# First two tiles of a macaron layer interleaved, with seven buffers for x in the feed-forward parts

## The chip, the cores and the metric

One Trainium2 chip; the program runs on 8 of its cores, each on its own two sequences. The metric is device time in microseconds (us) of the slowest core, the median over runs.

## What is computed

A macaron layer on x of shape (16, 2048, 1024) in f32: half a feed-forward block (FFN), attention without softmax, half an FFN with the same weights, each on a layer norm of its input and added to it.

```python
x = x + 0.5 * ffn(layernorm(x)); x = x + attn(layernorm(x)); x = x + 0.5 * ffn(layernorm(x))
# ffn: xr, xk = mu * x + (1 - mu) * x_prev   (x_prev: the token before)
#      sigmoid(xr @ W_r.T) * (square(relu(xk @ W_k.T)) @ W_v.T)
# attn: q, k = elu(.) + 1, k gated before; causal (q k^T) v / sum(q * cumsum(k))
```

## The kernel before

A core has 2 x 2048 tokens, cut into 8 tiles of 512 tokens (`TT`), each of four blocks (b = 0 to 3) of 128 tokens. The program runs over 24 positions p: 0 to 7 the first FFN on the 8 tiles, 8 to 15 attention, 16 to 23 the second FFN. `y1s` and `y2s` in HBM carry x between the parts. Every engine's program is written out in order by hand; semaphores join them; there is no scheduler.

For one FFN position TensorE (PE) does three groups of 64 matmuls, each group filling all 8 PSUM banks in turn: K (`pe_wx`, W_k), R and V (`pe_xw`). I write K1 for the K group of tile 1, and so on. A bank is free for the next group once it is read: those of K by ScalarE's relu (L463; its square, L466, makes `kaT`), those of R by ScalarE's tanh (L472), those of V by VectorE's gate (L633), which multiplies into `prod`. Per block VectorE then adds `prod` to x in `xr` (L640), and SyncE stores it.

The input of a tile is prepared ahead. x comes from HBM into one of three buffers `xp` (`load_xp`, SyncE's queue); VectorE takes statistics (L543, L545); GpSimd makes `rstd` (`pool_rstd`); VectorE normalizes into `xn` (L554); SyncE issues a DMA transpose of each block into `xT` (L338). There is one `xT` and one `xn`. Then the mixing with the token before: ScalarE (L448) and VectorE (L590) in turn, 8 columns of channels into `xkT` for K and 8 into `xrT` for R; the R ones stand between the gates of the tile before. `prepared_at(m)` says at which position tile m is prepared: one ahead for tiles 1 and 17 and in attention, two ahead otherwise. Tile 0 is transposed on PE (`pe_first_transposes`, L195).

The three FFN weights of 4 MB each (f32 in HBM, cast to bf16 by the DMA) are loaded by GpSimd's queue in the order `w_fk` in four pieces, `w_fr`, `w_fv`. Later, one or two halves of attention weights are loaded per FFN position. For SyncE's queue the transposes of tile p+1 stand first at position p, then one x block, then `xr`, then three x blocks of tile p+2.

Of the kernel before, what the change touches and what calls it, by code (L numbers as in the profile page):

```python
# [18 lines left out]
NTS = T // TT  # L19
# [70 lines left out]
def build_program():  # L90
# [52 lines left out]
    prod = RB[:, 30720:32768].bitcast(F32).rearrange("p (s t) -> p s t", s=2)  # L143
    xkT = RC[:, 0:4096].rearrange("p (c t) -> p c t", c=8)
# [44 lines left out]
    def pe_first_transposes(t):  # L189
        psb = [banks.take(t, ("T", 0, k))[:].bitcast(BF16) for k in range(4)]  # L190
        for b in range(4):
            t.wait_ge(v_norm, b + 1)
            for cc in range(8):
                k, c = divmod(cc, 2)
                op = t.transpose(out=psb[k][:, c * 512 + b * 128:c * 512 + (b + 1) * 128],  # L195
                                 in_=xn[:, b, cc * 128:(cc + 1) * 128], identity=idb[:])
                if b == 3 and c == 1:
                    banks.done(op, ("T", 0, k))

    def pe_first_k(t):  # L200
# [28 lines left out]
    def pe_ffn(t, p):  # L229
        f = ffn_no(p)  # L230
        w, dw = (wf1, d_w) if p < NT else (wf2, d_w2)
        if p == 0:
            pe_first_k(t)
        else:
            if p == NT * 2:
                t.wait_ge(d_w2["w_fk"], 16)
            t.wait_ge(v_mix, 16 * f + 8)
            for jc in range(8):
                pe_wx(t, ("K", p, jc), w["k"], jc, xkT)
        if f % NT == 0:  # L240
            t.wait_ge(dw["w_fr"], 16)
        t.wait_ge(v_mix, 16 * f + 16)
        for g in range(8):
            pe_xw(t, ("R", p, g), w["r"], g, xrT)
        if f % NT == 0:
            t.wait_ge(dw["w_fv"], 16)
        t.wait_ge(act_ka, 8 * f + 8)
        for g in range(8):
            pe_xw(t, ("V", p, g), w["v"], g, kaT)
# [58 lines left out]
    def tensor_program(t):  # L308
        t.wait_ge(d_idb, 16)
        pe_first_transposes(t)  # L310
        for p in range(NPOS):
            if is_attn(p):
                pe_attn(t, p)
            else:
                pe_ffn(t, p)


    def load_xp(sy, q):
        n, b = divmod(q + NXR, 4)
# [20 lines left out]

    def sync_program(sy):
# [5 lines left out]
        load_xp(sy, 0)  # L347
        sy.dma_start(out=cmask[:], in_=CM).then_inc(d_cm, 16)
        sy.wait_ge(d_w0[3], 16)
        for q in range(1, 1 + NXP):  # L350
            load_xp(sy, q)
        for p in range(NPOS):
            n, m = p + 1, p + 2
            if is_attn(p):
                for b in range(3):
                    load_xr(sy, 4 * p + b)
            if n < NPOS and prepared_at(n) == p:
                for b in range(4):
                    load_xp(sy, 4 * n + b)
            if is_attn(p):  # L360
                banks.wait(sy, ("V", p, 7))
            if n < NPOS:
                for b in range(4):
                    transpose_block(sy, n, b)
                if prepared_at(n) < p:
                    load_xp(sy, 4 * n + 3)
            if p and not is_attn(p):
                for b in range(3):
                    load_xr(sy, 4 * p + b)
            if m < NPOS and prepared_at(m) == p:  # L370
                for b in range(3):
                    load_xp(sy, 4 * m + b)
            for b in range(4):
                q = 4 * p + b
                if is_attn(p):
                    banks.evacuated(sy, ("AV", p, 2 * b + 1))
                else:
                    sy.wait_ge(vy.sem, 4 * ffn_no(p) + b + 1)
                sy.dma_start(out=target(p)[rows(p, b), :], in_=xr[q % NXR][:]).then_inc(d_st[q % NXR], 16)
                if b == 1:  # L380
                    load_xr(sy, 4 * p + 3)
        for s in range(NXR):
            sy.wait_ge(d_st[s], 16 * len(range(s, 4 * NPOS, NXR)))
# [15 lines left out]

    def load_w_half(g, name, h):  # L400
# [4 lines left out]
    def gpsimd_program(g):  # L405
# [4 lines left out]
        for i in range(4):  # L410
            g.dma_start(out=wf1["k"][:, 2 * i:2 * i + 2, :],
                        in_=W["w_fk"].rearrange("p (c d) -> p c d", c=8)[:, 2 * i:2 * i + 2, :]
                        ).then_inc(d_w0[i], 16)
        pool_rstd(g, 0, 1, 4)
        load_w(g, "w_fr", wf1["r"], d_w["w_fr"])
        load_w(g, "w_fv", wf1["v"], d_w["w_fv"])
        g.dma_start(out=brep[:], in_=BVR).then_inc(d_brep, 16)
        for n in range(1, NPOS):
            pool_rstd(g, n)
            for i in {2: (0,), 3: (1,), 4: (2,), 5: (3, 4), 6: (5,), 7: (6,), 8: (7,)}.get(n, ()):  # L420
                load_w_half(g, ("w_g", "w_k", "w_q", "w_v")[i // 2], i % 2)
            if n == 2 * NT:
# [35 lines left out]
    def act_ffn(s, p):  # L458
        f, n = ffn_no(p), p + 1
        mixes = n < NPOS and not is_attn(n)  # L460
        for jc in range(8):
# [4 lines left out]
            s.activation(out=kaT[:, jc, :], in_=rl32[:, jc % 2, :], func=AF.Square,  # L466
                         scale=0.5).then_inc(act_ka, 1)
        for g in range(8):
            if f % NT:
                banks.evacuated(s, ("V", p - 1, g))  # L470
            ps = banks.wait(s, ("R", p, g))
            op = s.activation(out=th[:, g, :], in_=ps[:], func=AF.Tanh, scale=0.5)  # L472
            banks.release(op, ("R", p, g))
            if mixes and prepared_at(n) < p and g >= 4:
                act_mix(s, n, 2 * (g - 4))
                act_mix(s, n, 2 * (g - 4) + 1)
        if mixes:
# [46 lines left out]
    def scalar_program(s):  # L524
# [7 lines left out]
        for p in range(NPOS):  # L532
# [52 lines left out]
    def v_mixing(v, n, i):  # L585
# [5 lines left out]
                               in1=u32[:, m % 2, :], op0=ALU.mult, op1=ALU.add).then_inc(v_mix, 1)  # L591

# [6 lines left out]

    def v_ffn(v, p):  # L600
# [3 lines left out]
        if mixes:  # L604
            v_carry_in(v, n)
# [3 lines left out]
        if later:  # L609
            v_stats(v, m, 0)  # L610
        if n < NPOS and prepared_at(n) < p:
            v_normalize(v, n, 3)
        if later:
            v_stats(v, m, 1)
            v_stats(v, m, 2)
        if later:
            for b in range(3):
                v_normalize(v, m, b)
        if mixes:
# [3 lines left out]
        elif n < NPOS:  # L623
            v_affine(v, n)
        if mixes:
            banks.wait(v, ("R", p, 7))
        for b in range(4):
            q = 4 * p + b
            for h in range(2):
                g = 2 * b + h  # L630
                banks.evacuated(v, ("R", p, g))
                ps = banks.wait(v, ("V", p, g))
                op = v.scalar_tensor_tensor(out=prod[:, h, :], in0=th[:, g, :], scalar=1.0, in1=ps[:],  # L633
                                            op0=ALU.add, op1=ALU.mult)
                banks.release(op, ("V", p, g))
                if mixes:
                    v_mixing(v, n, 8 + g)
            banks.evacuated(v, ("V", p, 2 * b + 1))
            v.wait_ge(d_xr[q % NXR], 16 * (q // NXR + 1))
            op = v.tensor_tensor(out=xr[q % NXR][:], in0=prod.rearrange("p s t -> p (s t)"),  # L640
                                 in1=xr[q % NXR][:], op=ALU.add)
            vy.done(v, op)
        if later:
            v_stats(v, m, 3)
# [179 lines left out]
```

## Time and profile before

| | |
|---|---|
| median of 3 runs | 1435.96 us (1435.14 to 1436.81) |
| profiled execution, its own time | 1436.85 us |
| its span (slowest core, core 4) | 1435.2 us; cores 1427.0 to 1435.2 |
| PE busy | 1365.9 us, 95% |
| VectorE, ScalarE, GpSimd busy | 59%, 42%, 8% |
| DMA | 137 GB/s mean |

Times of the profile count from the span's start. PE is the engine with the most work by far; idle time of another engine matters only where PE waits for it.

### The profile page before, as it was taken

The page shows a single profiled execution, that of the slowest core. Times are in us where ns is not written, and L with a number is a line of the kernel's source. Part 1 is how long each engine was busy: PE and PEld are TensorE (multiplying, and loading weights), DVE is VectorE, ACT ScalarE, POOL GpSimd, SP SyncE. Part 2 cuts the span into 40 slices and gives each one's busy share as a digit, 9 for nine tenths or more (in the row PEclk, how much of TensorE's full clock was granted, in tenths as well). Part 3 has the DMA queues.
Part 4 walks back from the last instruction along what each step waited for, and adds up shares of the span by engine and source line. Part 5 has one row for each costly group of instructions (what it writes and reads, how often), then busy time and mean ns, then how long its engine had stood idle before and what let it go on. Part 6 is the DMA issues. An engine that isn't in the chain of part 4 may idle for free.

```text
span 1435.2 us, 20747 instructions; the slowest of 8 cores (1427.0 to 1435.2 us)
## 1 busy us (share of the span) xinstructions
PE 1365.9 (95%) x6608; PEld 623.5 (43%) x6608; DVE 841.8 (59%) x1406; ACT 603.1 (42%) x980; POOL 119.2 (8%) x215
## 2 busy tenths in 40 slices
PE   4859999899999999999999999999999999999998
PEld 2323443344344444444444444444444444444443
DVE  6385567555667664725516674653725777766652
ACT  3353556354623332323213241322433556655662
POOL 2100101011001010100100110010101011111000
PEclk9979999999999999999999999999999999999999
DMA  9856765777651434131311424233196665666431
GB/s 166 184 153 177 209 168 169 196 202 192 169 183 59 147 84 123 60 87 61 89 60 59 142 80 103 89 89 117 46 160 164 203 188 180 191 206 166 155 121 74
DMA packets 141322, 196.22 MB, mean 137 GB/s; under 512 B 102432, under 2 KB 102432, under 8 KB 139552
## 3 DMA queue, kind: packets, MB, share of 16 engines
q1 hardware_dynamic: 138624, 173.66, 40.0%
q0 software_dynamic: 2592, 21.23, 8.8%
q8 instruction: 55, 0.90, 0.3%
q14 instruction: 51, 0.42, 0.1%
HBM read 141.65 MB, written 50.33 MB: 134 GB/s over the span
## 4 chain that ended last, share of the span: by engine, by line
PE 72%; DVE 7%; DMA 7%; SPq 6%; issue 4%; ACT 2%; POOL 1%; DVEq 0%; ACTq 0%; POOLq 0%
PE ps L217 31%; PE ps L225 25%; PE ps L277 8%; PE ps L293 8%; SPq L338 6%; DMA xp<-x 4%; DVE xr L640 2%; DVE RC L590 2%; DVE bst L543 1%; DVE RB L633 1%; ACT RC L448 1%; DMA RB<-w_fk 1%; DMA xT<-xn 1%; DMA xr<-x 1%; POOL rstd L394 0%
## 5 line engine op out<-in xcount | busy, mean ns | idle before, releaser
L217 PE MATMUL ps<-xT,RA 128*128 128x512 bf16 x1536 | 333.1, 379 | 2.1 <-DVE xT L597 1.3
L448 ACT ACTIVATE RC<-xT,cder 128x512 f32<-128x512 bf16 x256 | 177.3, 719 | 221.1 <-DVE RC L590 154.3
L217 PEld LDWEIGHTS ps<-xT,RA 128*128 128x128 bf16 x1536 | 149.9, 98 | 184.1 <-issue 3.8
L590 DVE SCALAR_TENSOR_TENSOR RC<-xT,cols_s,RC 128x512 bf16<-128x512 bf16 x256 | 185.6, 748 | 49.1 <-ACT RC L448 49.1
L543 DVE BATCH_NORM_STATS2 bst<-xp 128x6 f32<-128x512 f32 x186 | 119.2, 683 | 155.1 <-DMA xp<-x 98.1
L493 ACT ACTIVATE RC<-ps,cder 128x512 f32<-128x512 f32 x64 | 43.9, 687 | 219.7 <-PE ps L217 219.7
L391 POOL TENSOR_SCALAR vare<-mv 128x1 f32<-128x1 f32 x96 | 36.8, 383 | 1193.8 <-DVE mv L545 1193.6
L225 PE MATMUL ps<-RB 128*128 128x512 bf16 x512 | 117.5, 390 | 14.0 <-ACT RC L472 13.4
L217 PE MATMUL ps<-RC,RB 128*128 128x512 bf16 x448 | 102.7, 386 | 24.8 <-DVE RB L633 24.8
L293 PE MATMUL ps<-RB,RC 128*128 128x512 bf16 x544 | 120.0, 379 | 0.0
L277 PE MATMUL ps<-RC,RB 128*128 128x512 bf16 (+3 forms) x640 | 119.0, 348 | 0.0
L225 PE MATMUL ps<-RB,RC 128*128 128x512 bf16 x512 | 111.8, 379 | 3.1 <-DMA RB<-w_fr 3.1
L633 DVE SCALAR_TENSOR_TENSOR RB<-RC,ps 128x512 f32<-128x512 f32 x128 | 87.6, 684 | 42.2 <-PE ps L225 29.9
L217 PE MATMUL ps<-RC,RA 128*128 128x512 bf16 x512 | 111.8, 379 | 0.0
L225 PE MATMUL ps<-RA,RC 128*128 128x512 bf16 x512 | 111.8, 379 | 0.0
L225 PE MATMUL ps<-RA,RB 128*128 128x512 bf16 x512 | 111.8, 379 | 0.0
L225 PE MATMUL ps<-RA,xT 128*128 128x512 bf16 x512 | 111.8, 379 | 0.0
L472 ACT ACTIVATE RC<-ps 128x512 f32<-128x512 f32 x128 | 74.2, 592 | 70.0 <-PE ps L225 70.0
L513 ACT CAST RC<-ps 128x512 bf16<-128x512 f32 x48 | 27.9, 583 | 152.8 <-PE ps L277 152.8
L463 ACT ACTIVATE RB<-ps 128x512 f32<-128x512 f32 x128 | 75.0, 586 | 32.1 <-PE ps L217 28.4
L466 ACT ACTIVATE RB<-RB 128x512 bf16<-128x512 f32 x128 | 80.6, 630 | 11.7
L277 PEld LDWEIGHTS ps<-RC,RB 128*128 128x128 bf16 x640 | 60.0, 98 | 58.3
(62 smaller groups left out, 1170.9 us busy)
## 6 DMA issues: line engine op xcount, KB each, us to landing
xr<-x SPq DMA_DIRECT2D x32, 512.0 KB, 5.7
y1s<-xr SPq DMA_DIRECT2D x32, 512.0 KB, 2.8
xp<-y1s SPq DMA_DIRECT2D x32, 512.0 KB, 3.5
xr<-y1s SPq DMA_DIRECT2D x32, 512.0 KB, 4.9
y2s<-xr SPq DMA_DIRECT2D x32, 512.0 KB, 3.3
xp<-y2s SPq DMA_DIRECT2D x32, 512.0 KB, 4.6
xr<-y2s SPq DMA_DIRECT2D x32, 512.0 KB, 5.5
y<-xr SPq DMA_DIRECT2D x32, 512.0 KB, 2.9
```

The costliest lines, as they stand in the source:

```text
L217: op = t.matmul(out=ps[:], lhsT=w[:, cc, jc * 128:(jc + 1) * 128], rhs=act[:, cc, :], start=(cc == 0), stop=(cc == 7))
L225: op = t.matmul(out=ps[:], lhsT=act[:, cc, b * 128:(b + 1) * 128], rhs=w[:, cc, h * 512:(h + 1) * 512], start=(cc == 0), stop=(cc == 7))
L277: op = t.matmul(out=ps[:, lo:TT], lhsT=KT[:, cc, j * 128:(j + 1) * 128], rhs=qT[:, cc, lo:TT], start=(cc == 0), stop=(cc == 7))
L293: op = t.matmul(out=ps[h][:], lhsT=aT[:, j, b * 128:(b + 1) * 128], rhs=Vb[:, j, h * 512:(h + 1) * 512], start=(j == 4 * ti), stop=(j == l ...
L338: sy.dma_start(out=xT[:, :, X0 + b * 128:X0 + (b + 1) * 128], in_=xn[:, b, :], transpose=True).then_inc(d_xT, 16)
L448: s.activation(out=u32[:, m % 2, :], in_=xT[:, cc, X0 - 1:X0 - 1 + TT], func=AF.Identity, scale=om[:, cc:cc + 1]).then_inc(act_u, 1)
L463: op = s.activation(out=rl32[:, jc % 2, :], in_=ps[:], func=AF.Relu)
L466: s.activation(out=kaT[:, jc, :], in_=rl32[:, jc % 2, :], func=AF.Square, scale=0.5).then_inc(act_ka, 1)
L472: op = s.activation(out=th[:, g, :], in_=ps[:], func=AF.Tanh, scale=0.5)
L543: op = v.bn_stats(out=bst[:, b, h, :], in_=x[:, h * 512:(h + 1) * 512])
L590: v.scalar_tensor_tensor(out=dst[:, cc, :], in0=xT[:, cc, X0:X0 + TT], scalar=mu[:, cc:cc + 1], in1=u32[:, m % 2, :], op0=ALU.mult, op1=AL ...
L633: op = v.scalar_tensor_tensor(out=prod[:, h, :], in0=th[:, g, :], scalar=1.0, in1=ps[:], op0=ALU.add, op1=ALU.mult)
```

## The change

In the first two tiles PE's order becomes K0, R0, K1, V0, R1, V1 instead of K0, R0, V0, K1, R1, V1. R0 runs over the weight in four pieces, so `w_fr` is loaded in four. The x of tile 1 is loaded by GpSimd's queue between `w_fk` and `w_fr`; SyncE no longer waits for `w_fk`. Tile 1 has a `kaT` of its own (`ka1`). Between the transposes of tile 0 stand 58 matmuls of the identity by itself, whose result nobody reads.

In both FFNs x has seven buffers (`xp` and four in memory that the part doesn't use yet or any more), so all of tile p+3 is loaded at position p (positions 0 and 16 load p+2 as well). The transposes of tile p+2 are issued at the end of position p, ahead of its last store. VectorE takes four statistics and then four normalizations at the start of a position. At positions 0 and 16 it prepares tile p+2 after the first mixings. ScalarE's first eight mixings of the next tile stand behind tanh 2 to 5 instead of 4 to 7. The last block of the program is added and stored in two halves.

TensorE, the head of the program; `ps<-idb,xn` are the transposes, `ps<-RC,RB` x64 a K group (first K0), `ps<-RB,RC` an R group, `ps<-RB` a V group. Before:

```order
L195 MATMUL ps<-idb,xn 128x128 x32
L207 MATMUL ps<-RC,RB 128x512 x64
L225 MATMUL ps<-RB,RC 128x512 x64
L225 MATMUL ps<-RB 128x512 x64
L217 MATMUL ps<-RC,RB 128x512 x64
L225 MATMUL ps<-RB,RC 128x512 x64
L225 MATMUL ps<-RB 128x512 x64
```

After, from the second block's transposes on (`ps<-idb` are the identity matmuls, `ps<-RB,RA` is V1 with `ka1`):

```order
L216 MATMUL ps<-idb,xn 128x128 x8
L221 MATMUL ps<-idb 128x128 x8
L216 MATMUL ps<-idb,xn 128x128 x8
L221 MATMUL ps<-idb 128x128 x4
L216 MATMUL ps<-idb,xn 128x128 x8
L221 MATMUL ps<-idb 128x128 x26
L230 MATMUL ps<-RC,RB 128x512 x64
L245 MATMUL ps<-RB,RC 128x512 x64
L255 MATMUL ps<-RC,RB 128x512 x64
L263 MATMUL ps<-RB 128x512 x64
L263 MATMUL ps<-RB,RC 128x512 x64
L263 MATMUL ps<-RB,RA 128x512 x64
```

K1 moved ahead of V0, and the identity matmuls stand between the transposes.

GpSimd, from the third `rstd` of tile 0 to the first of tile 1. Before, then after:

```order
L391 TENSOR_SCALAR vare<-mv 128x1
L394 TENSOR_TENSOR rstd<-vare,mhalf 128x1
L398 DMA RB<-w_fr 128x8192
L398 DMA RB<-w_fv 128x8192
L417 DMA brep<-bv_rep 128x1024
L391 TENSOR_SCALAR vare<-mv 128x1
```

```order
L477 TENSOR_SCALAR vare<-mv 128x1
L480 TENSOR_TENSOR rstd<-vare,mhalf 128x1
L505 DMA RA<-x 128x1024 x4
L489 DMA RB<-w_fr 128x2048 x4
L484 DMA RB<-w_fv 128x8192
L508 DMA brep<-bv_rep 128x1024
L477 TENSOR_SCALAR vare<-mv 128x1
L480 TENSOR_TENSOR rstd<-vare,mhalf 128x1
```

Four blocks of x (into memory of RA) moved ahead of `w_fr`, which is in four pieces now.

VectorE, position 16 (first tile of the second FFN): L590/L720 x8 is the mixing of tile 17 for K, L633/L735 the gates of tile 16. Before (from the second statistics of tile 18):

```order
L543 BN_STATS bst<-xp1 128x6 x2
L545 BN_AGGR mv<-bst 128x2
L543 BN_STATS bst<-xp2 128x6 x2
L545 BN_AGGR mv<-bst 128x2
L554 TENSOR_SCALAR xn<-xp0,mv,rstd 128x1024
L554 TENSOR_SCALAR xn<-xp1,mv,rstd 128x1024
L554 TENSOR_SCALAR xn<-xp2,mv,rstd 128x1024
L590 SCALAR_TENSOR_TENSOR RC<-xT,cols_s,RC 128x512 x8
L633 SCALAR_TENSOR_TENSOR RB<-RC,ps4 128x512
L590 SCALAR_TENSOR_TENSOR RC<-xT,cols_s,RC 128x512
```

After (the normalizations of the last block and then the gate L735 follow directly behind these rows):

```order
L720 SCALAR_TENSOR_TENSOR RC<-xT,cols_s,RC 128x512 x8
L673 BN_STATS bst<-xp0 128x6 x2
L675 BN_AGGR mv<-bst 128x2
L673 BN_STATS bst<-xp1 128x6 x2
L675 BN_AGGR mv<-bst 128x2
L684 TENSOR_SCALAR xn<-xp0,mv,rstd 128x1024
L673 BN_STATS bst<-xp2 128x6 x2
L675 BN_AGGR mv<-bst 128x2
L684 TENSOR_SCALAR xn<-xp1,mv,rstd 128x1024
L673 BN_STATS bst<-RB 128x6 x2
L675 BN_AGGR mv<-bst 128x2
L684 TENSOR_SCALAR xn<-xp2,mv,rstd 128x1024
```

The preparation of tile 18 moved from ahead of the eight mixings to behind them, in front of the gates.

```diff
@@ -196,18 +217,35 @@
+            for _ in range((20, 8, 4, 26)[b]):
+                t.matmul(out=banks.ps[7][:, 0:128], lhsT=idb[:], rhs=idb[:], start=True, stop=True)
+    def pe_first_r(t):
+        ps = {}
+        for cc in range(8):
+            t.wait_ge(v_mix, 8 + cc + 1)
+            if cc % 2 == 0:
+                t.wait_ge(d_w0["w_fr"][cc // 2], 16)
...
     def tensor_program(t):
         t.wait_ge(d_idb, 16)
         pe_first_transposes(t)
-        for p in range(NPOS):
+        pe_first_k(t)
+        pe_first_r(t)
+        pe_k(t, 1)
+        pe_v(t, 0)
+        pe_r(t, 1)
+        pe_v(t, 1)
+        for p in range(2, NPOS):
...
+    def load_x(sy, n, b):
+        x, loaded, _, prior = x_home[n, b]
+        if prior:
+            sy.wait_ge(v_norm, 4 * prior[0] + prior[1] + 1)
...
+    def sync_ffn(sy, p):
+        m = p + 2
+        if p:
+            for b in range(3):
+                load_xr(sy, 4 * p + b)
+        if p in (0, 2 * NT):
+            if p:
+                for b in range(3):
+                    load_x(sy, m, b)
+            for b in range(4):
+                transpose_block(sy, p + 1, b)
+            for b in range(3 if p else 0, 4):
+                load_x(sy, m, b)
+        if p + 3 < NPOS and prepared_at(p + 3) == p + 1:
+            for b in range(4):
+                load_x(sy, p + 3, b)
+        transposes = m < NPOS and prepared_at(m) == p
+        if p == 0:
+            for b in range(4):
+                transpose_block(sy, m, b)
+        store(sy, p, 0)
+        store(sy, p, 1)
+        load_xr(sy, 4 * p + 3)
+        store(sy, p, 2)
+        if p and transposes:
+            for b in range(4):
+                transpose_block(sy, m, b)
+        if p < NPOS - 1:
+            store(sy, p, 3)
+        else:
+            last_store(sy)
...
         pool_rstd(g, 0, 1, 4)
-        load_w(g, "w_fr", wf1["r"], d_w["w_fr"])
+        for b in range(4):
+            g.dma_start(out=x_block(1, b)[0], in_=X[rows(1, b), :]).then_inc(d_x1[b], 16)
+        load_w_pieces(g, "w_fr", wf1["r"])
...
+    def act_first_two(s):
+        act_first_ka(s)
+        for i in range(8):
+            act_mix(s, 1, i)
         for g in range(8):
+            act_tanh(s, 0, g)
+        for i in range(8, 16):
+            act_mix(s, 1, i)
+        act_ka_of(s, 1)
+
+    def act_ffn(s, p):
+        n = p + 1
+        mixes = n < NPOS and not is_attn(n)
+        early = mixes and prepared_at(n) < p
+        if p > 1:
+            act_ka_of(s, p)
+        for g in range(8):
+            act_tanh(s, p, g)
+            if early and 2 <= g < 6:
+                act_mix(s, n, 2 * (g - 2))
+                act_mix(s, n, 2 * (g - 2) + 1)
...
     def v_ffn(v, p):
         n, m = p + 1, p + 2
         mixes = n < NPOS and not is_attn(n)
         later = m < NPOS and prepared_at(m) == p
...
         if n < NPOS and prepared_at(n) == p:
             for step in range(4):
                 v_prep(v, n, step)
...
             banks.wait(v, ("K", p, 7))
             for i in range(8):
                 v_mixing(v, n, i)
-        elif n < NPOS:
-            v_affine(v, n)
-        if mixes:
+            if p == 0:
+                banks.wait(v, ("R", p, 7))
+                for i in range(8, 16):
+                    v_mixing(v, n, i)
+            for step in range(4):
+                v_prep(v, m, step)
+        else:
+            if later:
+                for b in range(4):
+                    v_stats(v, m, b)
+                for b in range(4):
+                    v_normalize(v, m, b)
```

## Rows read from the trace of the kernel before

**Rows 1.** Timeline, TensorE, first 140 us: start, length, line, tiles, count [idle, releaser]

```profile
10.82 1.01 PE L195 MATMUL ps<-idb,xn 128*128 128x128 bf16 x8 [10.82 <-DVE xn L554]
...
22.62 16.13 PE L207 MATMUL ps<-RC,RB 128*128 128x512 bf16 x64 [3.17 <-DVE RC L590]
...
41.84 13.97 PE L225 MATMUL ps<-RB,RC 128*128 128x512 bf16 x64 [3.09 <-DMA RB<-w_fr]
...
56.42 13.97 PE L225 MATMUL ps<-RB 128*128 128x512 bf16 x64 [0.61 <-DMA RB<-w_fv]
...
86.45 16.64 PE L217 MATMUL ps<-RC,RB 128*128 128x512 bf16 x64 [16.05 <-DVE RB L633]
...
130.38 6.50 PE L225 MATMUL ps<-RB 128*128 128x512 bf16 x16 [3.12 <-ACT RC L472]
...
136.71 13.98 PE L217 MATMUL ps<-RC,RB 128*128 128x512 bf16 x64
```

**Rows 2.** Timeline of TensorE, later stretches

```profile
184.94 3.61 PE L217 MATMUL ps<-RC,RB 128*128 128x512 bf16 x16 [0.38 <-DVE RB L633]
...
272.63 5.30 PE L225 MATMUL ps<-RB 128*128 128x512 bf16 x16 [4.40 <-ACT RC L472]
...
409.97 41.60 PE L217 MATMUL ps<-xT,RA 128*128 128x512 bf16 x192
...
1138.62 13.98 PE L217 MATMUL ps<-RC,RA 128*128 128x512 bf16 x64
```

**Rows 3.** Timeline of VectorE, first 60 us

```profile
33.31 1.42 DVE L590 SCALAR_TENSOR_TENSOR RC<-xT,cols_s,RC 128x512 bf16<-128x512 bf16 x2 [0.26 <-ACT RC L448]
...
46.35 1.29 DVE L543 BATCH_NORM_STATS2 bst<-xp 128x6 f32<-128x512 f32 x2 [11.33 <-DMA xp<-x]
...
56.84 1.29 DVE L543 BATCH_NORM_STATS2 bst<-xp 128x6 f32<-128x512 f32 x2 [8.90 <-DMA xp<-x]
```

**Rows 4.** Page, costliest groups: the statistics of x

```profile
L543 DVE BATCH_NORM_STATS2 bst<-xp 128x6 f32<-128x512 f32 x186 | 119.2, 683 | 155.1 <-DMA xp<-x 98.1
```

**Rows 5.** Timeline of the DMA queue of SyncE (SPq), whole program

```profile
27.77 39.56 SPq L324 DMA_DIRECT2D xp<-x  x7
...
67.49 7.18 SPq L338 DMA_TRANSPOSE xT<-xn  x4
...
152.05 11.94 SPq L338 DMA_TRANSPOSE xT<-xn  x4
...
1150.43 5.63 SPq L338 DMA_TRANSPOSE xT<-xn  x4
```

**Rows 6.** Timeline of GpSimd (first row) and ScalarE near 150 us

```profile
152.47 0.60 POOL L402 DMA_DIRECT2D RA<-w_g  x1
...
165.98 1.33 ACT L448 ACTIVATE RC<-xT,cder 128x512 f32<-128x512 bf16 x2 [5.96 <-DMA xT<-xn]
```

**Rows 7.** Windows: engines' busy time (x count), granted clock, DMA share, GB/s

```profile
27.80:41.50 13.70, 10.95 (x51) 4.79 (x49) 6.09 (x10) 9.11 (x15) 0.00 (x0) 1.00 1.02 184
...
81.00:84.00 3.00, 0.00 (x0) 0.00 (x0) 2.75 (x4) 2.43 (x4) 0.00 (x0) 0.50 0.95 377
```

**Rows 8.** Timeline of ScalarE, first 60 us

```profile
37.33 0.60 ACT L463 ACTIVATE RB<-ps 128x512 f32<-128x512 f32 x1 [3.46 <-PE ps L207]
...
46.46 0.63 ACT L466 ACTIVATE RB<-RB 128x512 bf16<-128x512 f32 x1
```

**Rows 9.** Timeline of VectorE, second FFN's first tile

```profile
1100.17 1.29 DVE L543 BATCH_NORM_STATS2 bst<-xp 128x6 f32<-128x512 f32 x2
...
1108.56 1.28 DVE L543 BATCH_NORM_STATS2 bst<-xp 128x6 f32<-128x512 f32 x2 [1.96 <-DMA xp<-y2s]
...
1111.72 0.81 DVE L554 TENSOR_SCALAR xn<-xp,mv,rstd 128x1024 bf16<-128x1024 f32 x1 [0.85 <-POOL rstd L394]
...
1132.72 0.68 DVE L633 SCALAR_TENSOR_TENSOR RB<-RC,ps 128x512 f32<-128x512 f32 x1
```

**Rows 10.** Timeline of VectorE, last instruction of the program

```profile
1429.83 1.23 DVE L640 TENSOR_TENSOR xr<-RB,xr 128x1024 f32<-128x1024 f32 x1 [0.17 <-DVE RB L633]
```

More of the change, by code:

```diff
@@ L346, in sync_program @@
         load_xr(sy, 2)
-        load_xp(sy, 0)
+        load_x(sy, 0, 3)
         sy.dma_start(out=cmask[:], in_=CM).then_inc(d_cm, 16)
-        sy.wait_ge(d_w0[3], 16)
-        for q in range(1, 1 + NXP):
-            load_xp(sy, q)
         for p in range(NPOS):
-            n, m = p + 1, p + 2
             if is_attn(p):
[L355 to L381, printed above, removed]
+                sync_attn(sy, p)
+            else:
+                sync_ffn(sy, p)
         for s in range(NXR):
-            sy.wait_ge(d_st[s], 16 * len(range(s, 4 * NPOS, NXR)))
+            sy.wait_ge(d_st[s], 16 * len(range(s, 4 * NPOS - 1, NXR)))
+        sy.wait_ge(d_last, 32)
     def pool_rstd(g, n, first=0, end=4):
@@ L456, in act_affine, with act_first_ka, act_ka_of @@
                          bias=bcol[:, cc:cc + 1]).then_inc(act_xa, 1)
-    def act_ffn(s, p):
-        f, n = ffn_no(p), p + 1
-        mixes = n < NPOS and not is_attn(n)
+    def act_first_ka(s):
+        for jc in range(8):
+            ps = banks.wait(s, ("K", 0, jc))
+            op = s.activation(out=th[:, jc, :], in_=ps[:], func=AF.Relu)
+            banks.release(op, ("K", 0, jc))
+        for jc in range(8):
+            banks.evacuated(s, ("K", 0, jc))
+            s.activation(out=kaT[:, jc, :], in_=th[:, jc, :], func=AF.Square,
+                         scale=0.5).then_inc(act_ka, 1)
+    def act_ka_of(s, p):
         for jc in range(8):
@@ L531, in scalar_program @@
             act_mix(s, 0, i)
-        for p in range(NPOS):
+        act_first_two(s)
+        for p in range(1, NPOS):
             if is_attn(p):
@@ L622, in v_ffn @@
                 v_mixing(v, n, i)
[L623 to L625 removed]
+            if p == 0:
[4 more added lines that the diff above has]
+                v_prep(v, m, step)
+        else:
+            if later:
+                for b in range(4):
+                    v_stats(v, m, b)
+                for b in range(4):
+                    v_normalize(v, m, b)
+            if mixes:
+                banks.wait(v, ("K", p, 7))
+                for i in range(8):
+                    v_mixing(v, n, i)
+            elif n < NPOS:
+                v_affine(v, n)
+        if mixes and p:
             banks.wait(v, ("R", p, 7))
         for b in range(4):
[L628 removed]
             for h in range(2):
                 g = 2 * b + h
[L631 to L636, printed above, removed]
[L637 to L644 removed]
+                v_gate(v, p, g)
+                if mixes and p:
+                    v_mixing(v, n, 8 + g)
+                if p == NPOS - 1 and b == 3:
+                    v_last_residual(v, h)
+            if p < NPOS - 1 or b < 3:
+                v_residual(v, p, b)
     def v_den(v, p):
```

195 lines of the change are left out of this document (134 added, 61 removed).

## The prediction

> **What bounds the kernel now.** I read the shares of the engines first: PE is busy 95% of the span, so only stretches in which PE stands still or runs slowly can be won. Then the timeline of PE, stretch by stretch. A group of 64 matmuls takes 13.8 us at full clock: 192 of them take 41.60 us from 409.97 on [rows 2], and no group of the second FFN takes longer. A tile of an FFN is three groups, 41.4 us. Measured by this, PE's time over the ideal lies in three places.
>
> First, the head. PE begins at 10.82 us, K0 runs from 22.62 for 16.13 us, R0 waits until 41.84 for `w_fr`, V0 until 56.42 for `w_fv`, and then K1 waits 16.05 us, until 86.45, and runs at the lower clock for its start (16.64 us) [rows 1]. K2 begins at 136.71. From 22.62, six ideal groups (82.9 us) would put K2 at 105.5.
>
> Second, positions 2 to 7: from K2 at 136.71 to attention at 409.97 are 273.3 us, where six tiles need 6 x 41.4 = 248.6. So 24.7 us are lost, in many small waits for banks that ScalarE or VectorE hadn't read yet, some followed by slow matmuls [rows 1, 2]. What is late behind them is x: of VectorE's 155.1 us of waiting ahead of the statistics, 98.1 are for `xp<-x` [rows 4]. With three buffers, the third block of tile p+2 is requested only when the transposes of tile p+1 have left SyncE's queue, which with half a weight beside them takes 11.94 us [rows 5].
>
> Third, the tail: VectorE's last addition ends at 1431.1, 4.1 us before the span's end [rows 10]. Attention and the second FFN show PE without waits worth naming; there is nothing to win, only something to lose.
>
> **The head, step by step.** All of K0 to K1 hangs on the DMA engines, which are fully used from 27.8 to 41.5 [rows 7]. `w_fk` has landed at 27.77, when SyncE goes on [rows 5]; `w_fr` takes until 41.84 and `w_fv` until 56.42, so 14.0 and 14.6 us for 4 MB each, with three blocks of x between them [rows 1]. An undisturbed block of x costs 524 KB at 377 GB/s, 1.4 us [rows 7].
>
> After the change x of tile 1 follows `w_fk`: 4 x 1.4 = 5.6 us, say 6, so it is there at 34, instead of 46.35 for its first block and 56.84 for its second [rows 3]. VectorE has mixed tile 0 until 34.73 [rows 3] and prepares tile 1 in 10.4 us (below), until 45. The transposes of a tile take 13.9 us from first issue to ScalarE's start when half a weight competes [rows 5, 6]; without one the issues alone take 5.63 us [rows 5]. The first is issued at about 39, the last at 45, beside `w_fr`: I take 52.5 for the last landing (bounds 49 and 67). ScalarE's relu and square of tile 0 take 37.33 to 47.09 [rows 8] and are over. Eight mixings take 6.7 us (1.42 for two and 0.26 of waiting [rows 3], four times), with 0.8 of lead: K1 may start at 60.
>
> R0 is fed by pieces of `w_fr`: 34 + 14.0 + 7 us of DMA time for the transposes = 55, plus 3.5 for the last 16 matmuls: 58.5. So mixing and weight come nearly together. I take K1 at 61. It is followed by V0 (`w_fv` at 55 + 14.6 = 70, needed at 75), R1 and V1: 4 x 13.8 = 55.3, so K2 at 116.3. VectorE prepares tile 2 from 71 to 82, gates tile 0 until 94, takes the statistics of tile 3, mixes tile 2 from about 103 to 110, and gates tile 1 from 110; V1 starts at 102.4 and asks for the bank of R1's seventh group at 113, when its tanh is just done. For a short wait there and matmuls at the lower clock behind the gap ahead of K1 (5.30 instead of 3.6 us for 16 behind a gap of 4.4 [rows 2], 6.50 behind one of 3.12 [rows 1]) I add 1.7: **K2 at 118.0, minus 18.7 us**. Bounds: 113 (transposes at 49) and 132.
>
> The identity matmuls I cost at nothing. They fill the gaps of 2.7, 1.2, 0.7 and 3.2 us between transposes and K0, and can win at most 16.13 - 13.8 = 2.3 us of K0 [rows 1]. But R0 then waits for `w_fr` anyway, and K1 for transposes whose time VectorE and the DMA set. If R0 were not waiting, they would be worth the 2.3.
>
> **Positions 2 to 7.** All of x is now requested a position earlier, so VectorE can only wait for the transposes. The loop is: transposes 13.9 us at most, four normalizations 3.2, eight mixings 6.7, eight gates with mixings and four additions 17.2 (four times 3.99, plus the last), less 1.4 of overlap: 39.6 us, under the 41.4 of PE. Also, all four statistics now come first, so the half weight is requested some 6 us into the transposes. So PE should not wait: 0.7 us left of 24.7, **minus 24.0**. Bounds: 0 and 8 left.
>
> **Position 16.** Here the change costs something. Before, tile 18 was prepared while ScalarE was busy with tanh; the first gate starts at 1132.72 and K17 at 1138.62 [rows 2, 9], with 5.9 us to spare. Now the preparation of tile 18 stands between the mixings, which ScalarE doesn't allow earlier, and the gates. A preparation takes 1100.17 to 1112.53 less the 1.96 of waiting for x: 10.4 us [rows 9]. The first gate moves to 1143.1 and frees its bank at 1143.8, 5.2 us after K17 wants it. Then K17 follows the gates at 3.99 us for two groups (0.38 + 3.61 [rows 2]) instead of 3.45: three times 0.54 = 1.6. The slow clock behind the gap adds 0.2 to 1.4. **Plus 7.5 us** (bounds 5 and 9). R17 and V17 aren't held: ScalarE has its relus done in time, and x of tile 19 is there. Position 0 has the same order, counted above.
>
> **The tail.** The last addition of 1.23 us becomes one of half that, and the last store half as large: minus 1.0 (bounds 0.3 and 1.6) [rows 10].
>
> Sum: -18.7 - 24.0 + 7.5 - 1.0 = -36.2. The profiled execution took 1436.85, so 1400.7; it was 0.9 above the median, which makes **1400 us**.
>
> **Rivals.** (1) The transposes of tile 1 get as little as that block did. They end when the weights do: 34 + 14 + 14.6 + a few = 66. Mixing ends at 74, K1 starts there, 13 us later: K2 at 131, sum -23: 1413. For it: the first block of tile 1, requested at 27.77 and seen at 46.35, took 18.6 us beside `w_fr` for 1.4 us of work [rows 3, 5]. Against it: the four transposes beside half of `w_g` took 13.9 [rows 5, 6]. 0.17. The Trainium skill ("DMA: Bandwidth & Descriptors", Queues, rings and completion order) says that each DMA engine takes turns between its queues packet by packet, not by bytes; if the packets of a transpose are much smaller than those of a weight, that rule gives 1413, where my reading of the row of four transposes gives 1400. The 18.6 us agree with it.
>
> (2) The small waits stay, since the DMA and not the number of buffers sets them: the halves of weights now meet x and stores. Then 15 of the 24.7 us stay: 1415. Against it: the second FFN moves the same x with three buffers and no wait, and the six tiles have DMA time to spare. 0.12.
>
> (3) The costs aren't there: the transposes land at 49 and K2 starts at 113, or VectorE's order at position 16 is hidden by something I overlook: 5 to 12 us less, 1388 to 1395. 0.14.
>
> (4) Slower than before: the loop of positions 2 to 7 becomes the bound. It takes 25.7 us besides the transposes; it decides from 41.4 - 25.7 = 15.7 us of transposes on. To eat all the gain it would need 36.2 / 6 = 6.0 more per tile, 21.8 us each: 1437 and more. 13.9 was measured beside half a weight, so each tile would need a whole weight's worth of disturbance. 0.03.
>
> (5) No change: GpSimd's longer list, fourteen issues where there were seven, holds back its `rstd` until the weights are through, so the head gains nothing, and rival 2 takes most of the rest: 0.02. The forecast itself: 0.52.
>
> **Numbers.** The range 1389 to 1416 takes in rivals 1 to 3 but for their ends. Measurement tells 0.2% (2.9 us) from no change. Faster 0.95, same 0.02, slower 0.03.
>
> **What would show it.** In the profile after: R0 interrupted by waits for `w_fr`, K1 at 58 to 64 after K0, K2 near 118; stretches of 13.8 us without waits from there on, attention starting near 367; at position 16 a wait of about 5 us for VectorE's gate ahead of the second K group, with three of about 0.4 in it; the last store at half size. K2 after 125 would make the first term wrong; waits for ScalarE's tanh or VectorE's gates at positions 3 to 7 the second; K17 without a wait the third.

## The result and the profile after

The changed kernel takes 1416.87 us (median; the lowest run 1416.24) against 1436.38 for the kernel before, measured side by side: ratio 0.9864, 95% interval 0.9845 to 0.9883. It is faster by 19.5 us, where 36.2 were forecast, and 0.9 us outside the range. One of its four executions, like some of most runs below, ran with one die's cores at a lower granted clock (1514.73 us): ratios leave such executions out, 1416.87 counts it and would be 1416.45 without it, and every time of an experiment below is the median without them. The profiled execution took 1417.28 us; its slowest core, core 6, has a span of 1414.2 us (cores 1406.8 to 1414.2).

TensorE's timeline after, to compare with [rows 1, 2]: start, length, line, tiles, count [idle before, releaser]. The three stretches are the head, the start of attention and of position 16, and the end.

```profile
19.56 2.50 PE L221 MATMUL ps<-idb 128*128 128x128 bf16 x26
22.94 13.97 PE L230 MATMUL ps<-RC,RB 128*128 128x512 bf16 x64 [0.88 <-DVE RC L720]
38.23 13.97 PE L245 MATMUL ps<-RB,RC 128*128 128x512 bf16 x64 [1.31 <-DMA RB<-w_fr]
72.90 15.49 PE L255 MATMUL ps<-RC,RB 128*128 128x512 bf16 x64 [20.70 <-DVE RC L720]
88.23 13.98 PE L263 MATMUL ps<-RB 128*128 128x512 bf16 x64
...
115.86 7.07 PE L263 MATMUL ps<-RB,RA 128*128 128x512 bf16 x32
126.63 8.75 PE L263 MATMUL ps<-RB,RA 128*128 128x512 bf16 x32 [3.71 <-ACT RC L582]
135.22 13.98 PE L255 MATMUL ps<-RC,RB 128*128 128x512 bf16 x64
...
383.86 41.60 PE L255 MATMUL ps<-xT,RA 128*128 128x512 bf16 x192
...
1071.22 13.98 PE L255 MATMUL ps<-RC,RA 128*128 128x512 bf16 x64
...
1117.46 15.60 PE L255 MATMUL ps<-RC,RA 128*128 128x512 bf16 x64 [4.63 <-DVE RB L735]
1132.89 13.98 PE L263 MATMUL ps<-RA,RC 128*128 128x512 bf16 x64
...
1395.34 13.98 PE L263 MATMUL ps<-RA,RB 128*128 128x512 bf16 x64
```

K2 starts at 135.22, only 1.5 us earlier than before (over the eight cores 126.3 to 135.2): the whole new order of the head gives nearly nothing. From there to attention at 383.86 are 248.64 us, exactly six tiles of 41.44 and 24.6 less than before. K17 waits 4.63 us and starts at the lower clock (0.51 granted from 1117 to 1120): R17 starts at 1132.89, where 1071.22 + 4 x 13.81 = 1126.47 would be without a wait, so 6.4 us are lost. From the last V group to the end of the span are 18.9 us, against 20.3 before (its last V group starts at 1414.89). Attention is unchanged on the slowest core (687.4 us, before 687.2); on half of the cores of the kernel before it took 685.4 to 685.7, which comes up again with the identity matmuls. Sum: -1.5 - 24.6 + 0.15 + 6.4 - 1.4 = -21.0, which is the difference of the spans. What lies around the span grew from 1.6 to 3.1 us; I can't say why.

So one question is left: what holds K1 until 72.90? SyncE's queue, with `xT<-xn` the transposes of tiles 1 and 2, to compare with [rows 5]:

```profile
39.20 24.20 SPq L385 DMA_TRANSPOSE xT<-xn  x4
...
87.49 6.85 SPq L385 DMA_TRANSPOSE xT<-xn  x4
95.70 3.25 SPq L394 DMA_DIRECT2D y1s<-xr  x2
107.75 0.33 SPq L377 DMA_DIRECT2D xr<-x  x1
```

ScalarE's first mixing of tile 1:

```profile
65.40 1.33 ACT L547 ACTIVATE RC<-xT,cder 128x512 f32<-128x512 bf16 x2 [21.75 <-DMA xT<-xn]
```

VectorE's first statistics and last normalization of tile 1, its addition to tile 0's fourth block, the first gate of position 16 and the last addition (against [rows 3, 9, 10]):

```profile
35.25 1.29 DVE L673 BATCH_NORM_STATS2 bst<-RA 128x6 f32<-128x512 f32 x2
...
44.40 0.81 DVE L684 TENSOR_SCALAR xn<-RA,mv,rstd 128x1024 bf16<-128x1024 f32 x1 [0.85 <-POOL rstd L480]
...
113.22 1.22 DVE L743 TENSOR_TENSOR xr<-RB,xr 128x1024 f32<-128x1024 f32 x1 [10.22 <-DMA xr<-x]
...
1116.63 0.68 DVE L735 SCALAR_TENSOR_TENSOR RB<-RC,ps 128x512 f32<-128x512 f32 x1
...
1411.12 0.69 DVE L753 TENSOR_TENSOR xr<-RB,xr 128x512 f32<-128x512 f32 x1 [0.17 <-DVE RB L735]
```

x of tile 1 is there when VectorE asks (no wait at 35.25), and the last block is normalized at 45.2, both as forecast. Then four transposes are issued from 39.20 and ScalarE sees the last only at 65.40. The row at 113.22 is the second loss: `xr` of tile 0's fourth block could be requested only at 107.75, when the store issued at 95.70 had landed, by the chain of waits 12.0 us later, beside `w_g` (requested at 92.06). VectorE then can't take the statistics and mixings that stand ahead of its gates, ScalarE's tanh of V1's banks is late, and V1 waits 3.71 us.

Where the transposes are is seen best in the packets of the DMA queues (q0 is GpSimd's with the weights, q1 SyncE's; packets, MB, share of 16 engines). The changed kernel from 40 to 60 us:

```profile
q0 software_dynamic: 535, 3.28, 97.8%
q1 hardware_dynamic: 393, 0.10, 4.6%
```

and from 60 to 66 us:

```profile
q1 hardware_dynamic: 3839, 0.98, 97.3%
q0 software_dynamic: 20, 0.02, 2.2%
```

A packet of a transpose is 0.98 MB / 3839 = 256 bytes, and the four blocks (1.05 MB) are some 4100 of them; one of a weight is 6.1 KB. While both queues have work they get on by nearly equal numbers of packets (0.73 to 1), which for the transposes is a tenth of their work in 20 us. `w_fv` lands at 60.1 (issued at 22.36, 37.7 us to landing), and then 3839 packets go in one piece: 65.4.

### The profile page after: what moved, and what is told of

Its sections match the earlier page's. It is cut to its first block, busy times and chain, and to the rows that moved or that the text cites. A ratio compares the mean times of both kernels' runs of the same rounds, so it can differ in the third digit from the quotient of the medians.

```text
span 1414.2 us, 20886 instructions; the slowest of 8 cores (1406.8 to 1414.2 us)
## 1 busy us (share of the span) xinstructions
PE 1363.3 (96%) x6666; PEld 630.2 (45%) x6666; DVE 844.1 (60%) x1407; ACT 603.4 (43%) x980; POOL 119.0 (8%) x222
## 4 chain that ended last, share of the span: by engine, by line
PE 87%; DVE 3%; DMA 3%; SPq 2%; ACT 2%; issue 2%; POOL 1%; DVEq 0%; ACTq 0%; POOLq 0%
PE ps L255 37%; PE ps L263 34%; PE ps L316 8%; PE ps L332 8%; SPq L385 2%; DVE bst L673 1%; DVE RC L720 1%; ACT RC L547 1%; DMA xr<-x 1%; DMA y1s<-xr 1%; DMA xT<-xn 1%; PE ps L343 0%; ACT xT L554 0%; DMA xr<-y2s 0%; POOL rstd L480 0%
## 5 line engine op out<-in xcount | busy, mean ns | idle before, releaser
L720 DVE SCALAR_TENSOR_TENSOR RC<-xT,cols_s,RC 128x512 bf16<-128x512 bf16 x256 | 185.2, 747 | 126.3 <-ACT RC L547 126.1
L735 DVE SCALAR_TENSOR_TENSOR RB<-RC,ps 128x512 f32<-128x512 f32 x128 | 87.3, 685 | 86.9 <-PE ps L263 74.1
L477 POOL TENSOR_SCALAR vare<-mv 128x1 f32<-128x1 f32 x96 | 33.1, 344 | 1098.0 <-DVE mv L675 1097.8
L332 PE MATMUL ps<-RB,RC 128*128 128x512 bf16 x544 | 120.0, 379 | 0.0
L255 PE MATMUL ps<-RC,RB 128*128 128x512 bf16 x448 | 99.4, 383 | 20.7 <-DVE RC L720 20.7
L263 PE MATMUL ps<-RB 128*128 128x512 bf16 x448 | 97.8, 379 | 0.0
L263 PE MATMUL ps<-RB,RC 128*128 128x512 bf16 x448 | 97.8, 379 | 0.0
L570 ACT ACTIVATE RB<-ps 128x512 f32<-128x512 f32 x120 | 71.2, 593 | 59.6 <-PE ps L255 59.3
L316 PEld LDWEIGHTS ps<-RC,RB 128*128 128x128 bf16 x640 | 60.1, 98 | 58.2
L743 DVE TENSOR_TENSOR xr<-RB,xr 128x1024 f32<-128x1024 f32 x63 | 76.9, 1220 | 12.6 <-DMA xr<-x 10.2
L875 DVE SCALAR_TENSOR_TENSOR xr<-ps,rden,xr 128x512 f32<-128x512 f32 x64 | 44.9, 746 | 65.1 <-PE ps L332 44.9
```

The source lines that it names most:

```text
L255: op = t.matmul(out=ps[:], lhsT=w[:, cc, jc * 128:(jc + 1) * 128], rhs=act[:, cc, :], start=(cc == 0), stop=(cc == 7))
L263: op = t.matmul(out=ps[:], lhsT=act[:, cc, b * 128:(b + 1) * 128], rhs=w[:, cc, h * 512:(h + 1) * 512], start=(cc == 0), stop=(cc == 7))
L316: op = t.matmul(out=ps[:, lo:TT], lhsT=KT[:, cc, j * 128:(j + 1) * 128], rhs=qT[:, cc, lo:TT], start=(cc == 0), stop=(cc == 7))
L332: op = t.matmul(out=ps[h][:], lhsT=aT[:, j, b * 128:(b + 1) * 128], rhs=Vb[:, j, h * 512:(h + 1) * 512], start=(j == 4 * ti), stop=(j == l ...
L570: op = s.activation(out=rl32[:, jc % 2, :], in_=ps[:], func=AF.Relu)
L720: v.scalar_tensor_tensor(out=dst[:, cc, :], in0=xT[:, cc, X0:X0 + TT], scalar=mu[:, cc:cc + 1], in1=u32[:, m % 2, :], op0=ALU.mult, op1=AL ...
```

## Experiments

My theory after the result: K1 waits for the transposes of tile 1, and these finish only when the weights ahead are through, as in rival 1. Its rivals: the transposes are slow by themselves or behind x; the identity matmuls or the order of ScalarE hold the head; it is only the size of the weights' packets. All edits are against the changed kernel, whose own time was taken twice more for comparison.

**`w_fv` held back until tile 1 is transposed.**

```diff
-        load_w(g, "w_fv", wf1["v"], d_w["w_fv"])
-        g.dma_start(out=brep[:], in_=BVR).then_inc(d_brep, 16)
         for n in range(1, NPOS):
             pool_rstd(g, n)
+            if n == 1:
+                g.wait_ge(d_xT, 64)
+                load_w(g, "w_fv", wf1["v"], d_w["w_fv"])
+                g.dma_start(out=brep[:], in_=BVR).then_inc(d_brep, 16)
```

> The changed kernel, with w_fv (and brep) requested by GpSimd only when the four transposes of tile 1 have landed. In the changed kernel these took from 39.2 to about 65.4 us, and K1 started at 72.9. Theory A (they starve beside the weights, and finish only when w_fv is through): they land near 51 to 54, K1 starts at 59 to 62, w_fv then lands near 67 to 70, before V0 wants it at 73 to 76; K2 some 11 to 14 us earlier than 135.2; time 1403 to 1407. Theory B (the transposes are slow by themselves or behind w_fr and x alone): they land at 65 as before, w_fv lands near 80, K1 at 73, V0 starts at 87 or later as before; time 1416 to 1418.

Measured: 1405.54 us, ratio 0.9792 (0.9757 to 0.9826); the executions lie far apart, 1401.19 to 1415.61, and so do the cores' spans in the profiled one, which was the longest, 1394 to 1413. SyncE's queue on its slowest core, then TensorE:

```profile
38.70 10.15 SPq L385 DMA_TRANSPOSE xT<-xn  x4
...
72.83 26.58 SPq L385 DMA_TRANSPOSE xT<-xn  x4
```

```profile
58.27 16.91 PE L255 MATMUL ps<-RC,RB 128*128 128x512 bf16 x64 [6.64 <-DVE RC L722]
...
121.81 8.96 PE L263 MATMUL ps<-RB,RA 128*128 128x512 bf16 x32 [12.09 <-ACT RC L584]
```

The same transposes, issued at the same time, now take 12.1 us (ScalarE starts at 50.77), and K1 starts 14.6 us earlier. That settles what held K1. But the gain doesn't arrive on every core: the transposes of tile 2 are now issued from 72.83, just behind the blocks of x of tile 3, and meet `w_g` (requested at 78.06; `w_fv` landed at about 72.3), and take 26.58 us; everything behind them on the queue is late (VectorE waits 18.61 us for `xr`), and V1 waits 12.09 us, on one core not at all; K2 starts between 114.6 and 130.6 on the eight cores. The stall moved to the next set of transposes, which I had not expected.

**Small pieces.** `w_fr` and `w_fv` in eight pieces each:

```diff
-        load_w_pieces(g, "w_fr", wf1["r"])
-        load_w(g, "w_fv", wf1["v"], d_w["w_fv"])
+        for i in range(8):
+            g.dma_start(out=wf1["r"][:, i:i + 1, :],
+                        in_=W["w_fr"].rearrange("p (c d) -> p c d", c=8)[:, i:i + 1, :]
+                        ).then_inc(d_w0["w_fr"][i // 2], 16)
...
```

> The changed kernel with w_fr and w_fv requested by GpSimd in eight pieces each (2 KB written per partition and piece, instead of four pieces of 4 KB and one of 16 KB); order, bytes and waits stay. Theory A1 (the DMA engines take turns between the two queues packet by packet, so the transposes' share beside w_fv grows as its packets shrink): the transposes of tile 1 land 4 to 10 us earlier than 65, K1 starts at 63 to 69, time 1407 to 1413. Theory A2 (the share doesn't hang on the packets' size): they land at 64 to 66, time as the changed kernel within 2 us.

Measured: 1415.75 us, ratio 0.9852 (0.9833 to 0.9871); beside it the changed kernel once more:

> The changed kernel itself once more, as the base for the others of this call. 1415 to 1418 if the cores' scatter in the head repeats; a median as low as 1412 would say that the difference of the run without identity matmuls (1412.2) is scatter between calls and not an effect.

1414.83 us, ratio 0.9853 (0.9836 to 0.9871). No difference: the 4 to 10 us of theory A1 didn't come. The DMA queues with small pieces, 40 to 60 and 60 to 66 us, and ScalarE's first mixing of tile 1:

```profile
q0 software_dynamic: 1729, 3.14, 97.0%
q1 hardware_dynamic: 1390, 0.35, 13.8%
```

```profile
q1 hardware_dynamic: 2834, 0.70, 94.5%
q0 software_dynamic: 171, 0.30, 26.2%
```

```profile
66.25 1.33 ACT L553 ACTIVATE RC<-xT,cder 128x512 f32<-128x512 bf16 x2 [21.31 <-DMA xT<-xn]
```

The weights' packets are now 1.8 KB, and 1390 instead of 393 packets of the transposes get through beside 1729 of the weights: 0.80 to 1, again about one for one. So the share does follow the packets. It doesn't help, since the 16 DMA engines are full until 66 us either way: what the transposes gain the weights lose (171 of their packets now come after 60), and a transpose is done only with its last packet. Of these two edits only less work ahead of them helped, the run before.

**The first half of `w_g` held until `xr` of tile 0's fourth block has landed.**

```diff
                 if i == 4:
                     banks.wait(g, ("V", 1, 7))
+                if i == 0:
+                    g.wait_ge(d_xr[0], 32)
```

> The changed kernel, with GpSimd's first half of w_g requested only when the fourth block of xr of tile 0 has landed. In the changed kernel VectorE waits 10.22 us for that block, the first store and this load taking long beside w_g; the mixings of tile 2 come late, V1 waits 3.71 us for a tanh and then runs 1.7 us at the lower clock. Theory (w_g is what slows the store and the load): VectorE's wait shrinks below 3 us, V1 has no wait, K2 starts 4 to 5.5 us earlier, time 1411.5 to 1413. Rival (they wait behind the transposes of tile 2 in SyncE's queue): the wait stays over 6 us, 0 to 2 us less.

Measured: 1414.31 us, ratio 0.9844 (0.9826 to 0.9861), over the 1411.5 to 1413 that were expected. V1 waits on no core, and K2 follows it directly (core 6):

```profile
115.78 13.98 PE L263 MATMUL ps<-RB,RA 128*128 128x512 bf16 x63
129.59 13.98 PE L255 MATMUL ps<-RC,RB 128*128 128x512 bf16 x63
```

`xr` is requested at 97.91 instead of 107.75. The wait's cause is shown, but of the 5.5 us that V1 lost on the profiled core the kernel's time gets back 0.5 to 2.1, which is hardly more than the changed kernel's own spread (1414.83 to 1416.45 in three measurements); V1's wait in the changed kernel differs from core to core, 0 to 3.7 us.

**Tile 18 prepared ahead of the first mixings at position 16**, as before the change:

```diff
             for step in range(4):
                 v_prep(v, n, step)
+            if p:
+                for step in range(4):
+                    v_prep(v, m, step)
...
-            for step in range(4):
-                v_prep(v, m, step)
+                for step in range(4):
+                    v_prep(v, m, step)
```

> The changed kernel, with VectorE's preparation of tile 18 put back ahead of the mixings of tile 17 (position 16 only). Theory (the order of VectorE is what holds the second K group of the second FFN, 4.63 us of waiting and 15.60 instead of 13.98): no wait of PE there, 6.4 us less, 1410.5. Rival (the preparation waits for its x or for the transposes of tile 17 and delays the mixings instead): 0 to 3 us less.

Measured: 1407.66 us, ratio 0.9801 (0.9778 to 0.9824), 7.2 to 8.8 us less than the changed kernel. From the second FFN's first group to its last V group are 317.7 us on every core, as before the change; in the changed kernel they were 324.1 to 325.4, so the order cost 6.4 us on the slowest core and up to 7.7 on others. K17 has no wait and runs at full clock:

```profile
1109.82 13.98 PE L255 MATMUL ps<-RC,RA 128*128 128x512 bf16 x64
```

**No identity matmuls.**

```diff
-            for _ in range((20, 8, 4, 26)[b]):
-                t.matmul(out=banks.ps[7][:, 0:128], lhsT=idb[:], rhs=idb[:], start=True, stop=True)
```

> The changed kernel without the 58 matmuls of the identity. Theory (the head is set by the transposes of tile 1, whose end doesn't depend on K0): K0 takes 16.1 instead of 13.97 us, R0 starts at about 39 to 40, K1 at 72.9 as before; time unchanged within 1 us. Rival (they give their 2.1 us to the end): 1419.

Measured: 1412.22 us, ratio 0.9827 (0.9808 to 0.9846). As this looked faster than with them, both were taken again on one chip:

> The changed kernel without identity matmuls, beside the changed kernel. It measured 1412.2 alone, against 1416.9 and 1415.5 of the changed kernel in other calls. If they cost time (by a reason I don't know yet): 1411 to 1413 and K1 earlier on the slowest core. If it was scatter of the head's transfers: within 2 us of the run beside it.

> The changed kernel a third time, on the same chip as the next run: 1414 to 1418.

Measured: 1413.13 us, ratio 0.9835 (0.9819 to 0.9850), and with them 1415.00 us, ratio 0.9847 (0.9831 to 0.9863). The four times without them lie between 1412.93 and 1413.44, the four with them between 1413.99 and 1415.58: they cost 1.9 us, more than the 1 us within which the time was expected to stay. (The intervals of the ratios overlap, as they also hold the scatter of the kernel before.) The traces show where, and it isn't the head. Attention, from its first group to the second FFN's first, takes 685.4 to 685.8 us on all cores of both runs without them, and 687.0 to 688.3 on those of the changed kernel. There TensorE waits twice in attention for VectorE's work on `xT` (L729), on core 2 of the last run 1.11 us near 445 us, and VectorE has waited 1.18 us for `xT<-xn`: those four transposes take 6.7 us of SyncE's queue, without the identity matmuls 5.4. Why 58 matmuls at the start make transposes slower 400 us later isn't shown. K0 and K1 in the first run without them:

```profile
22.69 15.92 PE L228 MATMUL ps<-RC,RB 128*128 128x512 bf16 x63 [3.17 <-DVE RC L718]
...
72.06 16.82 PE L253 MATMUL ps<-RC,RB 128*128 128x512 bf16 x63 [18.24 <-DVE RC L718]
```

K0 is 2 us slower without them, and K1 starts no later, as it waits for the transposes: at the head they gain nothing.

**Four buffers instead of seven in the first FFN.**

```diff
-                home = (xs_s[0:4] + xp_s)[(4 * (n - 1) + b) % 7]
+                home = xs_s[b] if n == 1 else (xp_s + xs_s[0:1])[b]
```

> The changed kernel with four buffers for x in the first FFN instead of seven (tile 1 keeps its own four); the order of SyncE's queue stays, so each block of tile p+3 is requested when the same block of tile p+2 is normalized. Theory C (what won the 24.7 us of positions 2 to 7 is that all of x is requested ahead of the tile's stores and transposes, not the number seven): no wait of PE at positions 2 to 7, time as the changed kernel within 1.5 us. Rival D (seven are needed to hide the load): waits for VectorE return, 5 to 25 us more.

Measured: 1422.21 us, ratio 0.9902 (0.9888 to 0.9917), 7.4 us more than the changed kernel on the same chip (1414.83), where at most 1.5 were expected. SyncE's queue and TensorE at position 0:

```profile
85.77 4.76 SPq L371 DMA_DIRECT2D xp<-x  x3
91.87 0.33 SPq L371 DMA_DIRECT2D RA<-x  x1
92.36 14.42 SPq L385 DMA_TRANSPOSE xT<-xn  x4
```

```profile
127.99 8.55 PE L263 MATMUL ps<-RB,RA 128*128 128x512 bf16 x32 [5.49 <-ACT RC L582]
```

At positions 2 to 7 TensorE has no wait with four buffers either, and K2 to attention are 248.64 us on all cores in both. So the 24.6 us there don't need seven buffers. That all blocks of a tile are requested a position earlier fits: VectorE's waits for x from 140 to 400 us, 70.6 us before the change, are gone with seven buffers and with four. But the other new orders of these positions (statistics ahead of normalizations, transposes at the end, ScalarE's mixings behind earlier tanh) stayed in, and how the 24.6 us divide among them isn't shown. The other three buffers are worth their 7 us at position 0, where the loads of tile 3 otherwise stand on the queue ahead of the transposes of tile 2 and wait for a free buffer.

**The three edits that gained, and ScalarE's tanh of tile 0 ahead of the mixings of tile 1.** The last as

```diff
-        for i in range(8):
-            act_mix(s, 1, i)
         for g in range(8):
             act_tanh(s, 0, g)
-        for i in range(8, 16):
+        for i in range(16):
             act_mix(s, 1, i)
```

> The changed kernel with four edits together: w_fv requested after the transposes of tile 1 have landed; the first half of w_g after the fourth xr block of tile 0 has landed; tile 18 prepared ahead of the mixings of tile 17; ScalarE's tanh of tile 0 ahead of its mixings of tile 1. If the three waits found are independent: K1 at 56 to 59, V1 without a wait, K2 near 115, no wait at position 16: 1388 to 1393. If w_fv in its new place meets the loads of x or the transposes of tile 2 so that V0 or V1 waits: 1395 to 1405.

Measured: 1396.80 us, ratio 0.9727 (0.9712 to 0.9741), 4 us above what was expected for independent waits; it lies in the range of the other case, but neither V0 nor V1 waits on any core. ScalarE's tanh and first mixing:

```profile
52.10 4.03 ACT L586 ACTIVATE RC<-ps 128x512 f32<-128x512 f32 x8 [7.06 <-PE ps L245]
55.94 1.39 ACT L551 ACTIVATE RC<-xT,cder 128x512 f32<-128x512 bf16 x2
```

With the transposes there at 51, the mixings now stand behind a tanh that R0 allows only at 52.1: K1 starts at 63.50. So without that edit:

> The changed kernel with three of the four edits of the run with all of them: w_fv after the transposes of tile 1, the first half of w_g after the fourth xr block of tile 0, tile 18 prepared ahead of the mixings of tile 17; ScalarE's tanh of tile 0 stays behind its mixings of tile 1. Theory (in the run with all four the tanh put first held the mixings of tile 1 until R0 was through, which cost K1 some 4 us): K1 at 57 to 59 instead of 62, time 1391 to 1394. Rival (K1 at 58 makes V1 wait for a tanh, as with w_fv moved alone): 1396 to 1402.

Measured: 1392.57 us, ratio 0.9691 (0.9676 to 0.9707). TensorE's timeline:

```profile
58.85 16.53 PE L255 MATMUL ps<-RC,RB 128*128 128x512 bf16 x63 [4.91 <-DVE RC L724]
...
102.84 13.98 PE L263 MATMUL ps<-RB,RA 128*128 128x512 bf16 x63
116.65 13.98 PE L255 MATMUL ps<-RC,RB 128*128 128x512 bf16 x63
```

The transposes of tile 2 now take 8.8 us of SyncE's queue, and V1 doesn't wait. The three together save 22.3 to 23.9 us, about what they save one by one (10.9 + 8.8 + 2.1 = 21.8 against 1416.45). What the later `w_g` takes away is the scatter behind an early K1: K2 now starts between 113.5 and 116.8 on the eight cores, where with `w_fv` alone it was 114.6 to 130.6, and the four times lie within 1.1 us instead of 14.4.

**K1 at full clock.** On top of this, 85 identity matmuls between R0 and K1, and one tanh of tile 0 ahead of the mixings so that a bank is free for them:

```diff
+        if p == 1:
+            t.wait_ge(banks.free[banks.n % 8], banks.n // 8)
+            for _ in range(85):
+                t.matmul(out=banks.ps[banks.n % 8][:, 0:128], lhsT=idb[:], rhs=idb[:], start=True, stop=True)
...
+        act_tanh(s, 0, 0)
         for i in range(8):
             act_mix(s, 1, i)
-        for g in range(8):
+        for g in range(1, 8):
             act_tanh(s, 0, g)
```

> As the kernel with the three edits, and the wait between R0 and K1 filled with 85 matmuls of the identity into a bank that one early tanh has freed. Theory (the lower clock behind the gap costs K1 1.5 to 3 us: 15.3 to 16.9 instead of 13.97 in all runs): K1 takes 14 us, 2 us less than the kernel with three edits, 1389 to 1392. Rival (the time goes into the next wait, for w_fv or for VectorE's gates): within 1 us of it.

Measured: 1391.47 us, ratio 0.9683 (0.9668 to 0.9698):

```profile
51.03 4.91 PE L273 MATMUL ps<-idb 128*128 128x128 bf16 x85
58.08 13.76 PE L255 MATMUL ps<-RC,RB 128*128 128x512 bf16 x62 [2.14 <-ACT RC L590]
```

K1 takes 13.8 instead of 16.5 us here, but only 1.1 us reach the end, where 2 were expected, and the intervals overlap; K2 starts no earlier on the latest core (116.86 against 116.81), so that the clock's cost reaches the end isn't shown. It is the lowest time of all: 45.5 us below the kernel before (1436.96) and 23.5 below the changed one (1415.00), both on the same chip.

## Why the prediction was wrong

- **Positions 2 to 7**, forecast -24.0: right, -24.6. The reason given (all of x requested earlier) fits the traces, as VectorE's waits for x are gone, but it wasn't tested apart from the other new orders; that four buffers are enough came out only by trying.
- **Position 16**, forecast +7.5: right, +6.4; K17 waited 4.63 us where 5.2 were reckoned. Undoing the order gives it back.
- **Tail**, forecast -1.0: -1.4.
- **Identity matmuls at nothing**: right for the head, where they shorten K0 by 2.2 us and K1 waits for something else; but they cost 1.9 us, in attention, which nothing in the prediction foresaw.
- **The head**, forecast -18.7: wrong, -1.5. The failed step is "I take 52.5 for the last landing" of the transposes of tile 1. They landed at 65.4, near the bound of 67, and K1 started 11.9 us after the 61 forecast. The other 5.3 us of the 17.2 missing are the waits behind: I added 1.7 for a wait ahead of V1 and the lower clock, and V1's wait and slow matmuls took 5.55 and K1's clock 1.5. `w_fr`, on the other hand, came earlier than I had it, since the transposes took next to nothing from it: R0 was over at 52.2 instead of 58.5, and nothing came of that.

Rival 1 had the mechanism, and with it K1 at 74 (measured 72.9) and K2 at 131; its missing 4 us are the second wait, of V1 for tanh behind the late `xr`. The Trainium skill ("DMA: Bandwidth & Descriptors", Queues, rings and completion order), cited there, has each DMA engine switch between its queues after a packet; the counts of 0.73 and 0.80 to one agree with it.

The row that I leaned on instead, four transposes taking 13.9 us beside half of `w_g`, could be read in two ways: as a share of the engines, or as "half a weight first, then the transposes", which is some 7 us + 6.5 us. Both fit it, and they part only beside a longer transfer. The trace of before could have told them apart. Its queues from 156 to 161 us, and from 162 to 166:

```profile
q0 software_dynamic: 103, 0.84, 88.1%
q1 hardware_dynamic: 67, 0.01, 2.2%
```

```profile
q1 hardware_dynamic: 2866, 0.74, 109.7%
q0 software_dynamic: 5, 0.00, 0.1%
```

67 packets while the weight runs (1030 went from 152 to 156, before it filled the engines), 2866 after it: at that rate no more than a small part of four transposes passes beside `w_fr` and `w_fv`, and they must end 5 to 6 us after the last weight. With the transposes at 51, as in the run of the three edits, K2 is at 116.65, close to the 118.0 of the forecast: the chain behind the failed step was sized rightly, but only once nothing met the next transposes.

## What to carry over

Four transposes of 128x1024 bf16 count as queued behind every large transfer that another queue has under way: add the rest of that transfer and then their own time, and look at the packets of each queue in short windows rather than at one duration. When a stall at the head is removed by moving work earlier, look up what the next transposes and the next `xr` will meet; here holding back `w_fv` alone moved the wait, on some cores, to the next set until `w_g` was requested behind it too. A preparation moved in front of gates costs its length less the slack that PE had there.

## What the runs showed of the hardware

- A saturated weight transfer lets a DMA transpose pass by packets, not by bytes: 393 packets of 256 bytes beside 535 of 6.1 KB, 1390 beside 1729 of 1.8 KB. 3839 of them alone take under 6 us on the 16 engines.
- SyncE's queue stands still behind such transposes: 24.2 and 26.6 us for four, against 5.6 to 6.9 beside nothing heavy. Stores and loads of x behind them are late too.
- Behind idle gaps of 4.6 to 20.7 us a group of 64 matmuls took 15.5 to 16.9 us instead of 13.97; in the changed kernel the granted clock was 0.50, the lower of its two levels (1.2 of 2.4 GHz), from 56 to 75 us, with TensorE idle from 52.2 to 72.9. With 85 small matmuls of the identity in the gap, and 2.14 us of idling behind them, it took 13.8.
